# Wide-head cross attention: inverse sums as four columns spread by TensorE, second key operand filled by DMA, and the queries' second half read from PSUM

## Chip, cores and metric

The program runs on the 8 cores of one Trainium2 chip, the same program on each core with two of the 16 batches. The time is device microseconds of the slowest core.

## What is computed

A decoder of two layers on x (16 batches x 256 rows x 128). Each layer is a self-attention, a cross-attention to a context of 1601 rows, and a feed-forward part, each with a residual and a layer norm:

```
x = layernorm(x + L0_attn(x))                  # 16 heads of 8, rotary
x = layernorm(x + L0_xattn(x, ctx))            # 16 heads of 64  <- the change is here
x = layernorm(x + x @ W.T ...)                 # L0_ffn
x = layernorm(x + L1_attn(x))                  # 16 heads of 8
x = layernorm(x + L1_xattn(x, ctx, ctx))       # 16 heads of 8
x = layernorm(x + L1_ffn(x))                   # 8 experts
```

L0_xattn is: q = x Wq, k = ctx Wk, v = ctx Wv, split in 16 heads of 64; softmax(q k^T / 8) v for each head; the heads joined and multiplied by Wo, plus bo. Inputs and outputs are float32.

## The kernel before, in words

`decoder` runs five stages one after the other: `attention8` ("rope"), `wide_attention` (L0_xattn and L0_ffn), `attention8` ("chunked"), `attention8` ("cross") and `experts`. Each stage computes, beside its own work, what the next one needs. The change touches only `wide_attention` and the functions that make its operands.

**Groups.** Inside `wide_attention` a head pair is a group: p = 0 to 7 in batch b = 0 and 1, G = 8b + p, so 16 groups. HB = 2 heads of DQ = 64 share the 128 partitions. The keys' 1601 rows are KT = 13 tiles of 128. For each group and tile t:
- TensorE, `scoresT` (L1380, L1381): turned scores (keys on partitions, 256 queries of both heads) = K1 x Q1 + K2 x Q2. K1 holds, for head i, the high f16 half of the keys on that head's 64 partitions and the low half on the other 64; Q1 holds the high half of the queries on both. K2 holds the high half of the keys once more, with ones on two rows of the other half; Q2 has the low half of the queries and, on these rows, minus the row maximum.
- ScalarE, L1483: exponentials to one of 8 buffers P. GpSimd, L1546 and L1549: the sum of the 13 exponential tiles to acc (128 x 512). In the last two groups DVE sums every second tile (L1641, L1644) to acc_dve.
- TensorE, `weigh` (L1393): values x exponentials, f32, to psO. ScalarE copies psO to oT (`copy_out`, L1491).

**Units beside the tiles.** `units(p, b)` lists other work of a group; `share` cuts the list in 13 parts, one behind each tile, and each engine runs its own share of each unit in that order (`delayed` moves score chunks one place forward for DVE). The units are: "A", one of 16 score chunks of the group two ahead (TensorE L1359, then DVE takes the row maximum, L1581; two banks, so a third chunk waits for DVE); "MT", the row maxima turned (L1367) and copied to Q2 (L1599); "Q", "K", "V", "C", "X": projections of queries, keys (`wide_context`, L272, L300 on ScalarE, L324 on DVE) and values (L281, L304) for later groups; "C2", one of four column pieces of the next group's K1 copied to K2 by ScalarE (L1501, two instructions each); "FG", the end of the group before; and "EW", "EN", "FT", "FW", "FN", the output projection, norms and feed-forward of batch 0. Values are made in batch 0's groups 5 to 7 and batch 1's groups 0 to 3. All these units that need PSUM take turns in three shared banks.

**FG before the change.** TensorE multiplies a 128x64 tile of ones with acc (L1406), which puts each head's sum of exponentials on all its 64 partitions (128x256); DVE takes the reciprocal of all of it (L1606) into rsum and multiplies oT by it (L1608) into ON, the f32 input of the output projection "EW" (L1415).

**Queries.** `wide_operands`, unit "Q": ScalarE copies the high half (L380), DVE subtracts for the low half (L406) and copies the high half to the other 64 partitions from Q1 in SBUF (L407).

**Sync engine.** It loads this stage's weights and those of the next (`later.load`), then spreads the next stage's queries (`later.spread`).

## Time and profile before

| | us |
|---|---|
| time, median of 3 runs | 889.03 (887.49 to 889.76) |
| the profiled execution: its time | 887.22 |
| its span on the slowest core (core 1) | 885.4 |
| spans of the 8 cores | 882.5 to 885.4 |
| PE busy | 745.4 (84%) |
| DVE busy | 643.6 (73%) |
| ACT busy | 546.1 (62%) |
| POOL busy | 410.4 (46%) |
| first score chunk of `wide_attention` | 139.3 |
| first L1380 | 151.1 |
| last sum (L1406) | 511.7 |

PE is TensorE's matmul, PEld its weight load, which runs beside it; DVE is VectorE, ACT ScalarE, POOL GpSimd, SP the sync engine. An f32 matmul stands in the trace as two records. Durations of PE records contain the way through the array, so back-to-back records overlap: the distance from start to start is what a matmul costs.

### The profile page before, as it was taken

To read this page: it belongs to the slowest core of one execution; us is meant where nothing else is said; L and a number is where in the kernel's file an instruction comes from. 1 tells how busy PE (TensorE), PEld (TensorE's weight loads), DVE (VectorE), ACT (ScalarE), POOL (GpSimd) and SP (SyncE) were. 2 spreads that over 40 slices of the span, in tenths; PEclk is the share of its full clock that TensorE was granted. 3 is DMA by queue.
4 is the path that set the end of the run, shared out by engine and by line. 5 is a ranking of instruction groups with operands and counts; after the bars stand their busy time and mean duration, and the time that the engine had idled before them with its cause. 6 is when DMAs were issued, how large, how long until landed. Compare 5 with 4: busy or idle time off the path is not lost. (4 is left out here: it accounts for less than half of the span.)

```text
span 885.4 us, 16135 instructions; the slowest of 8 cores (882.5 to 885.4 us)
## 1 busy us (share of the span) xinstructions
PE 745.4 (84%) x5660; PEld 360.5 (41%) x5660; DVE 643.6 (73%) x1349; ACT 546.1 (62%) x1030; POOL 410.4 (46%) x353
## 2 busy tenths in 40 slices
PE   2677875898889999999979965895899999998795
PEld 1333431344444555655535643442233333332342
DVE  2666867788887888788875747886887888981334
ACT  2244672477778788688758401590277777677694
POOL 4613430566666666666667724643022226300363
PEclk9989995899999999999999986897599999999798
DMA  6010102000000000000000001100010002100000
GB/s 178 21 33 6 29 1 73 1 1 1 1 1 1 1 1 1 1 1 1 1 1 1 15 2 37 25 2 12 1 34 29 28 28 60 37 1 1 1 1 12
DMA packets 17518, 15.14 MB, mean 17 GB/s; under 512 B 4596, under 2 KB 13558, under 8 KB 17438
## 3 DMA queue, kind: packets, MB, share of 16 engines
q1 hardware_dynamic: 14800, 11.65, 4.7%
q10 hardware_dynamic: 2638, 2.46, 1.0%
q8 instruction: 45, 0.74, 0.3%
q14 instruction: 35, 0.29, 0.1%
HBM read 12.27 MB, written 0.26 MB: 14 GB/s over the span
## 5 line engine op out<-in xcount | busy, mean ns | idle before, releaser
L1549 POOL TENSOR_TENSOR wide_acc<-wide_acc,exps 128x512 f32<-128x512 f32 (+1 forms) x164 | 209.4, 1277 | 91.9 <-ACT exps L1483 79.8
L1024 ACT ACTIVATE exps<-banks 128x512 f32<-128x512 f32 (+1 forms) x272 | 154.7, 603 | 108.8 <-PE banks L936 106.8
L1581 DVE TENSOR_REDUCE wide_mpart<-banks 128x1 f32<-128x400 f32 (+1 forms) x256 | 138.6, 572 | 49.1 <-PE banks L1359 37.4
L1483 ACT ACTIVATE exps<-banks 128x512 f32<-128x512 f32 (+1 forms) x208 | 122.2, 597 | 71.6 <-PE banks L1381 59.9
L1113 DVE TENSOR_REDUCE cross_mpart<-banks 128x1 f32<-128x400 f32 (+1 forms) x256 | 132.3, 568 | 31.7 <-PE banks L913 28.1
L1393 PE MATMUL banks<-exps,values 128*64 128x256 f32 (+1 forms) x832 | 111.4, 392 | 0.0
L1359 PE MATMUL banks<-keys,wide_Q 128*128 128x400 f16 (+1 forms) x256 | 85.6, 356 | 28.6 <-DVE wide_mpart L1581 20.9
L1380 PE MATMUL banks<-wide_Q,keys 128*128 128x256 f16 (+1 forms) x416 | 103.5, 276 | 3.5 <-ACT exps L1483 1.9
L1381 PE MATMUL banks<-wide_Q,wide_whole 128*128 128x256 f16 (+1 forms) x416 | 103.3, 276 | 0.0
L913 PE MATMUL banks<-keys,queries_apart 128*128 128x400 f16 (+1 forms) x256 | 84.6, 365 | 12.7 <-PEq L866 8.6
L936 PE MATMUL banks<-queries_apart,keys 128*128 128x512 f16 (+1 forms) x208 | 79.8, 391 | 5.7 <-DVEq L1138 2.8
L480 POOL TENSOR_TENSOR keys<-cross_raw,cross_hi 128x512 f16<-128x512 f32 (+1 forms) x32 | 30.2, 946 | 115.6 <-ACT cross_hi L473 115.2
L324 DVE TENSOR_TENSOR keys<-banks,keys 64x512 f16<-64x512 f32 (+1 forms) x128 | 73.4, 573 | 13.1 <-ACTq L301 9.6
L300 ACT ACTIVATE keys<-banks 64x512 f16<-64x512 f32 (+1 forms) x128 | 63.9, 499 | 27.1 <-PE banks L272 25.6
L1501 ACT ACTIVATE wide_whole<-keys 64x512 f16<-64x512 f16 (+1 forms) x128 | 68.7, 537 | 6.8 <-PEq L866 4.1
L949 PE MATMUL banks<-exps,values 128*32 128x256 f32 (+1 forms) x832 | 67.5, 397 | 0.0
L1393 PEld LDWEIGHTS banks<-exps,values 128*64 128x64 f32 (+1 forms) x832 | 51.4, 136 | 36.6 <-issue 19.1
L1359 PEld LDWEIGHTS banks<-keys,wide_Q 128*128 128x128 f16 x256 | 23.7, 98 | 82.8 <-DVE wide_mpart L1581 56.5
L281 PE MATMUL banks<-wide_wv_parts,contextT 128*128 128x512 f16 (+1 forms) x156 | 44.2, 395 | 10.0 <-DVEq L1150 3.3
L1380 PEld LDWEIGHTS banks<-wide_Q,keys 128*128 128x128 f16 (+1 forms) x416 | 41.5, 100 | 25.4 <-ACT exps L1483 6.9
L913 PEld LDWEIGHTS banks<-keys,queries_apart 128*128 128x128 f16 x256 | 22.9, 99 | 70.5 <-DVE cross_mpart L1113 48.3
L1381 PEld LDWEIGHTS banks<-wide_Q,wide_whole 128*128 128x128 f16 (+1 forms) x416 | 41.5, 100 | 15.6 <-issue 0.5
(232 smaller groups left out, 1163.4 us busy)
## 6 DMA issues: line engine op xcount, KB each, us to landing
moe_whole<-in_moe_w SPq DMA_DIRECT2D x16, 256.0 KB, 3.2
wide_whole<-in_ctx ACTq DMA_DIRECT2D x1, 768.0 KB
wide_whole<-in_ctx SPq DMA_DIRECT2D x1, 768.0 KB
wide_whole<-in_wide_wk ACTq DMA_DIRECT2D x1, 512.0 KB, 5.9
wide_whole<-in_wide_wv ACTq DMA_DIRECT2D x1, 512.0 KB, 8.4
queries_apart<-room SPq DMA_DIRECT2D x32, 16.0 KB, 1.8
room<-in_wide_wq SPq DMA_DIRECT2D x1, 512.0 KB, 4.1
wide_wo<-in_wide_wo SPq DMA_DIRECT2D x1, 512.0 KB, 4.1
```

Source lines behind the costliest of these rows:

```text
L324: nc.vector.tensor_tensor(K1[o, u[1] % 4, i, a:z], M(b, u)[r, 0:z - a], K1[r, u[1] % 4, i, a:z], ALU.subtract)
L913: last = nc.tensor.matmul(out[:, 0:z - a], QZ[:, par, 4 * g + j, t * 128:t * 128 + 128], KO[:, par, g, a:z], start=True, stop=True, skip_g ...
L936: nc.tensor.matmul(psB[0:kn[kt], i], KO[:, par, g, kt * 128:kt * 128 + kn[kt]], QZ[:, par, 4 * g + 2 * i:4 * g + 2 * i + 2, :], start=True ...
L1024: nc.scalar.activation(P[0:kn[kt], (g * STEPS + s) % 8].rearrange("p j q -> p (j q)"), psB[0:kn[kt], s % 2], ACT.Exp, scale=SCALE).then_in ...
L1113: nc.vector.tensor_reduce(mpart[:, t, j, part:part + 1], k.ps[:, score_banks[ch % AB], 0:cuts[part + 1] - cuts[part]], AX.X, ALU.max).then ...
L1359: nc.tensor.matmul(k.ps[:, SCORE_BANKS[ch % AB], 0:z - a], Q1[:, p % 4, i, t * 128:t * 128 + 128], K1[:, p % 4, i, a:z], start=True, stop= ...
L1380: nc.tensor.matmul(out, K1[:, p % 4, i, ks], Q1[:, p % 4, i, :], start=True, stop=False, skip_group_check=True)
L1381: last = nc.tensor.matmul(out, K2[:, p % 2, i, ks], Q2[:, p % 4, i, :], start=False, stop=True, skip_group_check=True)
L1393: last = nc.tensor.matmul(psO[i * DQ:(i + 1) * DQ, 0:S], V[0:kn[t], t, (2 * p + i) * DQ:(2 * p + i + 1) * DQ], P[0:kn[t], (p * KT + t) % 8 ...
L1483: nc.scalar.activation(P[0:kn[t], (p * KT + t) % 8].rearrange("k i q -> k (i q)"), psB[0:kn[t], (p * KT + t) % 2], ACT.Exp, scale=SCALE).t ...
L1549: nc.gpsimd.tensor_tensor(out[0:kn[t]], out[0:kn[t]], exps_of(p, t)[0:kn[t]], ALU.add).then_inc(p_summed, 1)
L1581: nc.vector.tensor_reduce(mpart[:, t, 1 - i, part:part + 1], k.ps[:, SCORE_BANKS[ch % AB], 0:cuts[part + 1] - cuts[part]], AX.X, ALU.max). ...
```

## The change

Three edits, all for the 64-dimension heads.

1. Inverse sums. FG's matmuls now have a 128x128 slice of acc as the stationary operand and one column of ones as the moving one, so the sums come out as four columns (2 heads x 2 query tiles, queries on partitions). DVE takes the reciprocal of 128x4 into `turned`. A new unit "FR" follows, one unit later in the list: TensorE multiplies each column, broadcast to 64, with the identity, which spreads the inverse sums over each head's 64 partitions in a PSUM bank; DVE multiplies oT by that bank into ON. Who waited for FG's end (`copy_out`, "EW") now waits for FR's.
2. The copy of K1's high half to K2 is made by two DMAs a group on the sync engine's queue in place of eight ScalarE instructions, and the four "C2" units are gone. The first two groups' copies are issued ahead of the stage's weight loads, the others behind them and ahead of the spread.
3. DVE's copy of the queries' high half to the other 64 partitions reads the PSUM bank (f32) in place of Q1 (f16).

```diff
@@ wide_operands, dve_unit "Q"
-                nc.vector.tensor_copy(Q1[o, p % 4, i, :], Q1[r, p % 4, i, :])
+                nc.vector.tensor_copy(Q1[o, p % 4, i, :], M(b, u)[r, 0:S])
@@ wide_attention, units
         if not (first and p == 0):
-            u.insert(len(u) // 2, ("FG", p))
+            at = len(u) // 2
+            u[at:at] = [("FG", p)]
+            u[at + 2:at + 2] = [("FR", p)]
         if not (last and p == 7):
             u[2:2] = [("MT", p)]
-            for i in range(4):
-                u[3 + 3 * i:3 + 3 * i] = [("C2", p, i)]
...
-    post = mixed([("FG", 0)] + [u for e in ends for u in e], others[5:])
+    post = mixed([("FG", 0), ("FR", 0)] + [u for e in ends for u in e], others[5:])
@@ sync
+                def copy_high(G):
+
+                    b, p = G // NP, G % NP
+                    sp.wait_ge(made.hi_ready, b * 32 + p * 4 + 4)
+                    if G < 2:
+                        sp.wait_ge(k2_set, G + 1)
+                    if due((G - 1) * KT):
+                        sp.wait_ge(t_full, (G - 1) * KT)
+                    for i in range(HB):
+                        r = slice(i * DQ, (i + 1) * DQ)
+                        sp.dma_start(K2[r, p % 2, i, :], K1[r, p % 4, i, :]).then_inc(k2_ready[p % 2], 16)
+
+                for G in range(2):
+                    copy_high(G)
                 for t, src in loads:
                     sp.dma_start(t[:], src).then_inc(w_ld, 16)
                 later.load(sp)
+                for G in range(2, NB * NP):
+                    copy_high(G)
                 for g in range(later.groups):
                     later.spread(sp, 0, g)
@@ tensor, scoresT
-                        pe.wait_ge(k2_ready, G * 4 + 4)
+                        pe.wait_ge(k2_ready[p % 2], (G // 2 + 1) * 32)
@@ tensor, end
                         for i in range(HB):
-                            for a in parts:
-                                last = nc.tensor.matmul(M(b, u)[i * DQ:(i + 1) * DQ, 0:S], ones[:], a[:, (u[1] - 1) % 2, i * S:i * S + S],
-                                                        start=(a is acc), stop=(a is parts[-1]), skip_group_check=True)
+                            for t in range(QT):
+                                at = i * S + t * 128
+                                for a in parts:
+                                    last = nc.tensor.matmul(M(b, u)[:, i * QT + t:i * QT + t + 1], a[:, (u[1] - 1) % 2, at:at + 128], ones[:],
+                                                            start=(a is acc), stop=(a is parts[-1]), skip_group_check=True)
+                        last.then_inc(filled(b, u), 1)
+                    elif u[0] == "FR":
+                        pe.wait_ge(inverse_ready, G + 1)
+                        begin(pe, b, u)
+                        for t in range(QT):
+                            for i in range(HB):
+                                last = nc.tensor.matmul(M(b, u)[i * DQ:(i + 1) * DQ, t * 128:t * 128 + 128],
+                                                        turned[:, i, t:t + 1].to_broadcast([128, DQ]), ident[:],
+                                                        start=True, stop=True, skip_group_check=True)
                         last.then_inc(filled(b, u), 1)
@@ scalar: copy_high and the "C2" units are gone
@@ vector, end
                     if u[0] == "FG":
+                        take(dve, b, u)
+                        nc.vector.reciprocal(turned[:].rearrange("p i t -> p (i t)"), M(b, u)[:, 0:HB * QT]).then_inc(freed(b, u), 1)
+                        dve.drain().then_inc(inverse_ready, 1)
+                    elif u[0] == "FR":
                         dve.wait_ge(ot_ready, G + 1)
                         take(dve, b, u)
-                        nc.vector.reciprocal(rsum[:], M(b, u)[:, 0:S])
-                        dve.drain()
-                        nc.vector.tensor_tensor(ON[:, gp, :], oT[:], rsum[:], ALU.mult)
+                        nc.vector.tensor_tensor(ON[:, gp, :], oT[:], M(b, u)[:, 0:S], ALU.mult)
                         dve.drain().then_inc(freed(b, u), 1)
```

## Rows read from the trace of the kernel before

**Rows 1.** The page's first part: busy us, share of the span, instructions.

```profile
PE 745.4 (84%) x5660; PEld 360.5 (41%) x5660; DVE 643.6 (73%) x1349; ACT 546.1 (62%) x1030; POOL 410.4 (46%) x353
```

**Rows 2.** Busy time by stretch; the header names the columns, "x" counts instructions.

```profile
core 1: us, PE busy (x) PEld busy (x) DVE busy (x) ACT busy (x) POOL busy (x), PEclk, DMA share, GB/s
151.00:173.00 22.00, 17.66 (x93) 8.49 (x95) 15.82 (x33) 7.55 (x14) 10.12 (x8) 0.81 0.00 1
...
217.00:240.00 23.00, 20.62 (x148) 11.24 (x148) 19.38 (x37) 17.48 (x34) 15.77 (x13) 1.00 0.01 1
...
307.00:330.00 23.00, 22.71 (x159) 12.48 (x157) 20.46 (x36) 19.55 (x38) 15.89 (x13) 1.00 0.00 1
...
442.00:465.00 23.00, 17.92 (x127) 9.35 (x127) 18.53 (x34) 13.43 (x26) 15.06 (x13) 1.00 0.01 1
```

**Rows 3.** Waits from 151 to 513 us: us in total, times, longest us.

```profile
PEld banks L1359 <- DVE wide_mpart L1581: 49.2, 87, 2.0
PE banks L1359 <- DVE wide_mpart L1581: 19.5, 34, 1.8
PE banks L1380 <- ACT exps L1483: 1.9, 6, 0.6
```

**Rows 4.** Timeline of PE around one FG: start us, us, instructions merged by xcount.

```profile
325.49 0.27 PE L1381 MATMUL banks<-wide_Q,wide_whole 128*128 128x256 f16 x1
325.69 0.65 PE L1406 MATMUL banks<-wide_acc,wide_ones 128*64 128x256 f32 x4
326.27 0.34 PE L1359 MATMUL banks<-keys,wide_Q 128*128 128x401 f16 x1
326.45 0.27 PE L1380 MATMUL banks<-wide_Q,keys 128*128 128x256 f16 x1
```

**Rows 5.** DVE lines by source: ns min/median/max, first and last start; L1585 by line.

```profile
L1606 DVE RECIPROCAL wide_rsum<-banks x16: 1745/1747/1759, 190.2 to 513.0; 128x256 f32<-128x256 f32 x16
L1608 DVE TENSOR_TENSOR queries_apart<-wide_oT,wide_rsum x16: 424/726/1521, 192.0 to 514.8; 128x256 f32<-128x256 f32 x16
L406 DVE TENSOR_TENSOR wide_Q<-banks,wide_Q x32: 403/422/428, 131.6 to 436.2; 64x256 f16<-64x256 f32 x32
L1585 DVE TENSOR_REDUCE wide_mfull<-wide_mpart 128x4 f32<-128x16 f32 x15 | 2.5, 170 | 1.4
```

**Rows 6.** Weight loads of f32 operands by source, and L1415 in PE's timeline.

```profile
L1406 PEld LDWEIGHTS banks<-wide_acc,wide_ones x64: 132/134/137, 187.2 to 511.8; 128*64 128x64 f32 x64
L1415 PEld LDWEIGHTS banks<-wide_wo,queries_apart x64: 190/192/338, 360.0 to 520.2; 128*128 128x128 f32 x64
360.10 3.74 PE L1415 MATMUL banks<-wide_wo,queries_apart 128*128 128x128 f32 x32
```

**Rows 7.** PE's timeline where it stood idle behind FG's work on DVE.

```profile
193.43 0.34 PE L1359 MATMUL banks<-keys,wide_Q 128*128 128x400 f16 x1 [0.89 <-DVE wide_mpart L1581]
...
462.34 0.34 PE L1359 MATMUL banks<-keys,wide_Q 128*128 128x401 f16 x1 [1.09 <-DVE wide_mpart L1581]
```

**Rows 8.** Groups by line: xcount, busy us, mean ns, idle before.

```profile
L1501 ACT ACTIVATE wide_whole<-keys 64x512 f16<-64x512 f16 (+1 forms) x128 | 68.7, 537 | 6.8 <-PEq L866 4.1
...
L407 DVE COPY wide_Q<-wide_Q 64x256 f16<-64x256 f16 x26 | 15.6, 601 | 0.4
```

**Rows 9.** DMA issues: xcount, KB each, median us from issue to landing.

```profile
queries_apart<-room SPq DMA_DIRECT2D x32, 16.0 KB, 1.8
...
room<-in_chunked_wq SPq DMA_DIRECT2D x1, 256.0 KB, 4.2
```

**Rows 10.** PE's timeline at the stage's start and at its end.

```profile
150.00 0.39 PE L1367 MATMUL banks<-identity,wide_MX 128*128 128x128 f16 x2 [1.45 <-DVE wide_MX L1591]
151.11 0.39 PE L1380 MATMUL banks<-wide_Q,keys 128*128 128x256 f16 x1 [0.71 <-DVEq L1600]
...
511.73 0.66 PE L1406 MATMUL banks<-wide_acc,wide_ones 128*64 128x256 f32 x4 [0.74 <-POOL wide_acc L1549]
...
515.30 5.25 PE L1415 MATMUL banks<-wide_wo,queries_apart 128*128 128x128 f32 x32 [2.48 <-DVEq L1609]
```

More of the change, by code:

```diff
@@ L329, in wide_context @@
     made.load, made.load_next, made.load_weights = load, load_next, load_weights
-    made.K1, made.V, made.whole, made.wl_ready = K1, V, whole, wl_ready
+    made.K1, made.V, made.whole, made.wl_ready, made.hi_ready = K1, V, whole, wl_ready, hi_ready
     return made
@@ L412, in wide_operands @@
     made.K1, made.K2, made.Q1, made.Q2, made.V, made.k2_set, made.set_queries = context.K1, K2, Q1, Q2, context.V, k2_set, set_queries
+    made.hi_ready = context.hi_ready
     return made
@@ L1217, in wide_attention @@
     NK, DQ, NP, HB = NKC, 64, 8, 2
-    KT, kn, kcuts = CKT, CKN, CCUTS
+    KT, kn = CKT, CKN
     LAG = 2
@@ L1233, in wide_attention @@
     besides = {5: others[:1], 6: others[1:3], 7: others[3:5]}
-    NO_BANK = ("EN", "FN", "A", "C2")
+    NO_BANK = ("EN", "FN", "A")
     def units(p, b):
@@ L1321, in wide_attention @@
         mfull = sb("mfull", [128, QT, HB])
-        ones = sb("ones", [128, DQ])
+        ones = sb("ones", [128, 1])
         oT = sb("oT", [128, S])
-        rsum = sb("rsum", [128, S])
+        turned = sb("sums_inverse", [128, HB, QT])
         y = sb("y", [128, QT, 128])
@@ L1334, in wide_attention @@
         p_summed, d_summed = sem("exps_summed"), sem("exps_summed_by_vector")
-        mx_ready, ot_ready, k2_ready = sem("max_ready"), sem("oT_ready"), sem("k2_ready")
+        mx_ready, ot_ready, inverse_ready = sem("max_ready"), sem("oT_ready"), sem("sums_inverse_ready")
+        k2_ready = [sem(f"k2_ready{i}") for i in range(2)]
         x1_ready, x2_ready, ve_ready, rstd_ready = sem("x1_ready"), sem("x2_ready"), sem("var_ready"), sem("rstd_ready")
@@ L1404, in end @@
                         for i in range(HB):
-                            for a in parts:
-                                last = nc.tensor.matmul(M(b, u)[i * DQ:(i + 1) * DQ, 0:S], ones[:], a[:, (u[1] - 1) % 2, i * S:i * S + S],
-                                                        start=(a is acc), stop=(a is parts[-1]), skip_group_check=True)
+                            for t in range(QT):
[12 more added lines that the diff above has]
+                                                        start=True, stop=True, skip_group_check=True)
                         last.then_inc(filled(b, u), 1)
                     elif u[0] == "EW":
-                        after(pe, b, ("FG", 0))
+                        after(pe, b, ("FR", 0))
                         pe.wait_ge(w_ld, 16 * len(loads))
@@ L1443, in unit @@
                         max_rows(b, b * 8 + p + 1, u)
-                    elif u[0] in ("FG", "EW", "FT", "FW"):
+                    elif u[0] in ("FG", "FR", "EW", "FT", "FW"):
                         end(b, b * 8 + p - 1, u)
@@ L1489, in copy_out @@
                     if not (b == 0 and p == 1):
-                        after(act, b if p else b - 1, ("FG", (p - 1) % 8))
+                        after(act, b if p else b - 1, ("FR", (p - 1) % 8))
                     nc.scalar.activation(oT[:], psO[:, 0:S], ACT.Copy).then_inc(ot_ready, 1)
-                def copy_high(G, p, c):
-                    if due((G - 1) * KT):
-                        act.wait_ge(t_full, (G - 1) * KT)
-                    if G < 2 and c == 0:
-                        act.wait_ge(k2_set, G + 1)
-                    a, z = kcuts[c], kcuts[c + 1]
-                    for i in range(HB):
-                        r = slice(i * DQ, (i + 1) * DQ)
-                        last = nc.scalar.activation(K2[r, p % 2, i, a:z], K1[r, p % 4, i, a:z], ACT.Copy)
-                    last.then_inc(k2_ready, 1)
                 def unit(b, u):
@@ L1511, in unit @@
                         made.act(act, b, u)
-                for c in range(4):
-                    copy_high(0, 0, c)
                 def body(b):
@@ L1523, in body @@
                             for u in share(us, t):
-                                if u[0] == "C2":
-                                    copy_high(b * 8 + p + 1, (p + 1) % 8, u[2])
-                                else:
-                                    unit(b, u)
+                                unit(b, u)
                 over_batches(body)
@@ L1652, in unit @@
                         add_max(b, (p + 1) % 8, u)
-                    elif u[0] in ("FG", "EW", "EN", "FW", "FN"):
+                    elif u[0] in ("FG", "FR", "EW", "EN", "FW", "FN"):
                         end(b, b - 1, b * 8 + p - 1, (p - 1) % 8, u)
-                    elif u[0] not in ("C2", "FT"):
+                    elif u[0] != "FT":
                         made.dve(dve, b, u)
```

## Prediction, written before the changed kernel was run

> **What bounds the kernel now.** Read first the busy times of the whole span: PE is busy 84% of it, DVE 73%, ACT 62%, POOL 46% [rows 1]. That only says which engine to follow. The change touches one stage, the cross attention with 64-dimension heads, from about 139 to 531 us. So read the busy times by stretch [rows 2]. The stage is made of 16 head-pair groups ("groups" below; 8 for each of the two batches), some 22 us each. The reader should see three kinds of stretch. In 217:240 (groups that also project keys, but no values) PE is busy 20.62 of 23 us, DVE 19.38 and ACT 17.48: no engine is full, PE is close. In 307:330 (groups that project keys and values) PE is busy 22.71 of 23 us: full. In 442:465 (the last groups with score chunks) PE is busy only 17.92, DVE 18.53. The granted clock is 1.00 in these three.
>
> Next, who stops PE. In the list of waits [rows 3], the score matmul L1359 waits for the row-maximum reduction L1581 on DVE 34 times, 19.5 us, and the turned scores L1380 for the exponentials on ACT 6 times, 1.9 us. These idle times start at the modelled end of a matmul, 0.16 us after the next could have started: L1359 is shown with 0.34 us, while the next instruction starts 0.18 us after it [rows 4]. So the real stops are 19.5 + 34 x 0.16 = 24.9 us for DVE and 1.9 + 6 x 0.16 = 2.9 us for ACT, 27.8 us in a stage of 360. PE's loader is shown waiting for L1581 87 times, 49.2 us [rows 3]; many of those waits are covered by a matmul still running. PE's own work is the floor, and these stops lie on top. Anything that adds PE work costs in full in a full group, and nothing where PE would have stood waiting.
>
> **The change, part by part.** It moves work off DVE and ACT and puts some on PE.
>
> (a) *Inverse sums, DVE side.* Removed for each group: the reciprocal over 128x256, 1.747 us, and a multiply of two SBUF operands with a median of 0.726 us (0.424 to 1.521) [rows 5]. Added: a reciprocal of 128x4. No row shows one; the nearest small instruction is L1585 with 0.170 us [rows 5], and I take 0.17 (from 0.15 to 0.4). The multiply now has one operand in PSUM, like L406 with 0.422 us [rows 5]; I take 0.42. One more drain and semaphore step I put at 0.1. Saved: 1.75 + 0.73 - 0.17 - 0.42 - 0.1 = 1.8 us of DVE a group. The multiply's spread from 0.424 to 1.521 us says that it sometimes waits for something; the Trainium skill ("SBUF — State Buffer", Who interferes with whom) says that a DVE instruction with two SBUF inputs contends with a GpSimd instruction that reads SBUF, and one with a single SBUF input does not. By that, the new multiply is always the short one.
>
> (b) *Inverse sums, PE side.* Now FG is two f32 matmuls, four records, which take 0.58 us from the start of L1406 to the next start, after a lead-in of 0.20 us against the 0.27 - 0.16 = 0.11 of an f16 matmul [rows 4]. The new FG has four f32 matmuls (eight records) that each load a full 128x128 stationary operand and stream one column. Its price is that of the loads: a load is shown with 134 ns for 64 f32 columns (L1406) and 190 ns for 128 (L1415), so 64 columns more cost 0.056 us and 128 cost 0.112; and L1415, which loads 128 f32 columns for every record, runs 32 records in 3.74 us, (3.74 - 0.16) / 32 = 0.112 each [rows 6]. So 8 x 0.112 = 0.90 us. Bounds: 0.45 if loads go twice as fast, as in the f16 records of L1367 (0.39 us for two at half clock [rows 10]); 8 x 0.19 = 1.5 if nothing overlaps. The Trainium skill ("TensorE: Matmul & The Clock Gate", LDWEIGHTS) gives a load time of columns / 1.2 ns, and a fast load only for 128 columns that aren't FP32; the two rows above agree (56 ns for 64 columns).
> The new FR has four matmuls, 64 columns loaded and 128 streamed: half the columns of the old FG's records at 0.58 / 4 = 0.145 each [rows 4], so 8 x 0.073 = 0.58 us; at worst L1415's pace, 0.90 us. With one more lead-in of 0.09: added are 0.90 + 0.58 + 0.09 - 0.58 = 1.0 us of PE a group, bounds 0.5 and 1.9. There are 14 such ends inside the stage. The 15th and 16th sum two accumulators, so FG there has 16 records x 0.112 = 1.8 against 1.15 us; with FR the 15th is 1.3 us more, and the 16th is costed in (f). On PE: 14 x 1.0 + 1.3 = 15.3 us, bounds 8 and 28.
>
> (c) *Second key operand by transfer.* Off ACT go 128 copies at a mean of 537 ns [rows 8], 8 a group, 4.3 us of its 17.5. Put on SP's queue are 32 transfers of 64 partitions x 3,202 bytes, 205 KB each. No transfer from SBUF to SBUF of this size stands in the trace; 16 KB ones take 1.8 us and 256 KB from memory 4.2 us [rows 9]. I take 3 to 4.5 us. The condition for them is the one the copies had (the scores of two groups earlier are done), so they start a group ahead, 22 us before the first reader, and the latency is hidden; were that cover gone, a group would wait its 4 us. The queue's order: the first two transfers go ahead of the weight loads of this stage, with operands already there; the other 14 pairs are queued behind the loads and in front of the later queries' spread, which comes after the stage's last group anyway. Direct gain: ACT's 2.9 us of stops.
>
> (d) *Queries' second half from PSUM.* Each of two copies a group: before, f16 from SBUF, a mean of 0.601 us [rows 8]; after, f32 from PSUM. The nearest row is L406, f32 from PSUM and the same 64x256, with 0.422 [rows 5]. I take 0.4: saved 0.2 each, 0.4 us a group, bounds 0 and 0.6.
>
> (e) *Order.* With the four copy units gone from the list that is cut over 13 steps, the others slide. The max-row transpose MT of batch 1's seventh group falls into the last step, so the next group's first matmul stands right behind it. The start of the stage shows this distance: MT at 150.00, first L1380 at 151.11 [rows 10], 1.1 us, which I charge once. In the first group MT comes later, which may take a short stop off; I count nothing.
>
> (f) *The end of the stage.* The last sum is a chain: old FG at 511.73, L1415 at 515.30, 3.6 us [rows 10]. New: 1.8 for FG, 0.2 + 0.2 to and through the small reciprocal, 0.1 + 0.2 across, FR 0.6 + 0.2, multiply 0.42 and 0.2 across: 3.9. I charge 0.4.
>
> **Where relief lands.** Six of the 34 DVE stops stand right behind the reciprocal and its multiply: the first with 0.89 in the second group and the last with 1.09 in the fourteenth [rows 7], the four between them 0.90 to 1.77, 6.85 us in all; with 6 x 0.16 they are 7.8 us and should go. In the full groups there is none there, since keys and values give PE other work. Of the other 28 stops, about 17 us, some 5 us are in 151:173, where two groups' score chunks run together (PE stands idle 22 - 17.66 = 4.3 us there, without the 0.16 at each stop [rows 2]) and little changes. Of the remaining 12.5 I take 8 as absorbed: DVE is 2.2 of some 19 us a group lighter, and FR itself is work for PE while it would stand. In sum: removed 7.8 (FG) + 2.9 (ACT) + 8 = 18.7 us; added 15.3 + 1.1 + 0.4 = 16.8; net about -2 us. The 87 - 34 waits of the loader that show no idle matmul time still delay some matmul by a few hundredths each; if half of them go, that is 1 to 2 us more. I take -4. The profiled execution, span 885.4 and time 887.2, so becomes 883; it lies 1.8 under the median of 889.0, and the forecast for the median is 885.
>
> **Rivals.** *Elastic relief.* All stops outside the first group go (24.9 + 2.9 - 5 = 23 us, and 2 more of the loader's) and PE's price is in its lower half (11 us, with 1.5 for (e) and (f)): -12, about 877. For it: DVE busy 19.38 of 23 falls to 17, ACT to 13, so PE alone is near its limit. Against: the order of the score chunks, of which two often stand together, stays.
> *PE pays in full (slower).* TensorE becomes the bound in all groups: the full-width f32 loads cost 1.4 us a group rather than 1.0 (14 x 1.4 + 1.7 = 21.3 us), and only stops with a direct cause go, 7.8 + 2.9 + 4 = 14.7. With 1.5 for (e) and (f) that is 21.3 + 1.5 - 14.7 = +8; with 1.2 us a group +5. I take 894. It decides from the point where the PE work added in a group is more than the waits removed there; for it speaks 307:330, where PE is busy 22.71 of 23 and nearly no DVE stop is left to pay.
> *The two cancel:* within 2.7 us of 889. Both sums are near 17 us, so this is quite possible.
> *A late transfer, or a PE stop at FR for the reciprocal.* FR stands one unit and up to four score chunks behind FG, over 3 us, and DVE answers in 0.2 to 1.5 us; the transfer has 22 us. If DVE lags by 2 us more, each group pays about 1 us: 900.
> *It doesn't do what it says:* copies from PSUM may be as slow as before (0.6). That costs 0.4 us of DVE a group and no more than 2 us in all; it stays within the cases above.
>
> **Chances.** Forecast (882 to 888) 0.40, three quarters of it faster; elastic 0.21; cancel 0.18; PE pays in full 0.17; late 0.04. A difference under 0.3% (2.7 us) can hardly be told from no change. So faster 0.30 + 0.21 = 0.51, same 0.10 + 0.18 = 0.28, slower 0.21. The range leaves out 900 and the outer half of elastic and of slower: 875 to 893.5.
>
> **What would show it.** DVE's busy time in the stage falls by some 35 us, ACT's by 65 us, PE's rises by 12 to 18 us, if the prices are right. The step from FG's first record to the next instruction is near 0.9 us, that of FR near 0.6. The stops behind FG in the second to fifth group disappear. In stretches such as 307:330, group length grows from 22.2 us by up to 0.5; in those such as 217:240 it shrinks by about 1. The forecast is wrong if full-width loads cost over 1.4 us a group, if PE waits for the reciprocal before FR, or if the loss of DVE and ACT work lets the stops in all groups vanish.

## The result and the profile after

The changed kernel takes 892.73 us (median of 7 runs), the kernel before 888.44 in the same series: a ratio of 1.0052, 95% interval 1.0038 to 1.0066. (Every ratio in this text leaves out the executions in which the cores of a die ran at a lower clock, so it is not exactly the quotient of the two medians.) It is 0.5% slower, 4.3 us, where 885 had been forecast. The profiled execution took 892.3 us with a span of 890.5.

Busy time of the whole span, to be read against [rows 1]:

```profile
PE 754.5 (85%) x5860; PEld 382.1 (43%) x5860; DVE 610.1 (69%) x1349; ACT 480.8 (54%) x902; POOL 409.5 (46%) x353
```

DVE lost 33.5 us (35 forecast), ACT 65.3 (65 forecast), PE gained 9.1 (12 to 18 forecast). The work moved as intended, and the kernel became slower all the same. By stretch, the same four stretches as in [rows 2]:

```profile
core 7: us, PE busy (x) PEld busy (x) DVE busy (x) ACT busy (x) POOL busy (x), PEclk, DMA share, GB/s
151.00:173.00 22.00, 18.49 (x104) 9.12 (x104) 15.12 (x31) 6.73 (x12) 11.38 (x9) 0.84 0.00 1
217.00:240.00 23.00, 20.07 (x152) 11.86 (x151) 16.36 (x36) 12.47 (x25) 14.93 (x13) 1.00 0.08 20
307.00:330.00 23.00, 23.00 (x171) 13.65 (x168) 17.41 (x38) 15.34 (x30) 15.81 (x14) 1.00 0.08 19
442.00:465.00 23.00, 21.27 (x140) 12.31 (x139) 14.11 (x31) 10.54 (x20) 12.88 (x11) 0.86 0.07 19
```

In 217:240 PE is busy 20.07 us where it was 20.62, with more work to do in each group: it stands idle 2.9 us, although DVE fell to 16.36 and ACT to 12.47. In 307:330 it is full, as before. In 442:465 the granted clock is 0.86, which was 1.00. The list of waits from 151 to 513 us, against [rows 3]:

```profile
PEld banks L1377 <- DVE wide_mpart L1593: 35.1, 45, 1.9
...
PE banks L1377 <- DVE wide_mpart L1593: 20.0, 31, 1.5
```

L1377 is the score matmul that was L1359, L1593 the row-maximum reduction that was L1581. The stops by ACT are gone from the list, but those by DVE are 31 times and 20.0 us where 34 times and 19.5 us stood. So it has to be found where these new stops are. No engine is shown waiting for a transfer of the second key operand in this list.

The prices themselves, by source line (against [rows 5]) and on PE's timeline (against [rows 4]):

```profile
L1617 DVE RECIPROCAL wide_sums_inverse<-banks x16: 172/172/183, 190.9 to 518.4; 128x4 f32<-128x4 f32 x16
...
L1622 DVE TENSOR_TENSOR queries_apart<-wide_oT,banks x16: 407/422/423, 197.1 to 519.5; 128x256 f32<-128x256 f32 x16
...
L407 DVE CAST wide_Q<-banks x32: 417/422/427, 131.0 to 440.6; 64x256 f16<-64x256 f32 x32
```

```profile
327.32 0.95 PE L1426 MATMUL banks<-wide_ones,wide_acc 128*128 128x1 f32 x8
328.13 0.27 PE L1398 MATMUL banks<-wide_Q,keys 128*128 128x256 f16 x1
...
331.37 0.66 PE L1434 MATMUL banks<-identity,wide_sums_inverse 128*64 128x128 f32 x8
331.96 0.28 PE L1398 MATMUL banks<-wide_Q,keys 128*128 128x256 f16 x1
```

FG takes 328.13 - 327.32 = 0.81 us here, in a group that makes keys and values, and 0.91 in groups 2 to 5, where another instruction stands behind it (0.90 forecast); FR takes 0.59 in both (0.58 forecast). The transfers, on the page's list of DMA issues (against [rows 9]), land in 3.1 us (3 to 4.5 forecast):

```profile
wide_whole<-keys SPq DMA_DIRECT2D x32, 200.1 KB, 3.1
```

**Where the time went.** Each group has 26 matmuls of the turned scores' first line (L1380 before, L1398 after). The start of every 26th gives the length of each group. For the third group on core 0, kernel before and then kernel after, PE's timeline:

```profile
200.67 0.27 PE L1380 MATMUL banks<-wide_Q,keys 128*128 128x256 f16 x1
...
223.02 0.27 PE L1380 MATMUL banks<-wide_Q,keys 128*128 128x256 f16 x1
```

```profile
202.33 0.27 PE L1398 MATMUL banks<-wide_Q,keys 128*128 128x256 f16 x1
...
225.58 0.27 PE L1398 MATMUL banks<-wide_Q,keys 128*128 128x256 f16 x1
```

22.35 us became 23.25. Worked out in this way from the profiled executions for every group and core, as medians over the eight cores (group 16 runs to its last such matmul, "tail" from there to the first output matmul, the L1415 of [rows 10]); the experiments below are in the same table. Group 1 is the first of batch 0, group 9 the first of batch 1. Groups 2 to 5 project keys but no values.

| kernel | 1 | 2-5 | 6 | 7-12 | 13 | 14 | 15 | 16 | tail |
|---|---|---|---|---|---|---|---|---|---|
| before | 27.8 | 88.6 | 24.8 | 137.6 | 24.3 | 19.7 | 17.7 | 14.9 | 8.2 |
| after | 26.8 | 93.3 | 23.4 | 138.2 | 23.8 | 20.8 | 16.5 | 16.2 | 9.6 |
| e1_after_spaced | 25.9 | 85.0 | 24.6 | 139.5 | 24.0 | 19.1 | 16.8 | 16.2 | 9.7 |
| e2_transfers_packed | 27.3 | 88.7 | 23.6 | 136.8 | 25.2 | 19.3 | 15.5 | 14.9 | 8.5 |
| e3_transfers_spaced | 27.8 | 87.6 | 24.3 | 136.6 | 23.4 | 20.5 | 16.0 | 14.9 | 8.0 |
| e4_sums_alone | 27.8 | 88.0 | 25.1 | 140.6 | 24.4 | 20.6 | 18.7 | 16.2 | 9.0 |
| e5_queries_alone | 25.9 | 88.8 | 23.5 | 136.8 | 24.0 | 19.7 | 17.7 | 14.9 | 8.2 |
| e6_transfers_queries | 25.9 | 87.7 | 23.8 | 136.0 | 23.0 | 20.5 | 16.0 | 14.9 | 8.0 |
| e7_spaced_2_to_5 | 25.6 | 85.0 | 23.6 | 138.2 | 23.8 | 19.3 | 16.5 | 16.2 | 10.1 |
| e8_columns_in_five | 25.9 | 85.0 | 23.8 | 136.0 | 23.0 | 21.5 | 15.6 | 14.9 | 8.1 |
| e9_last_order | 26.2 | 93.3 | 23.4 | 138.2 | 23.8 | 20.7 | 16.5 | 16.2 | 8.7 |
| e10_key_work_short | 26.2 | 89.6 | 23.4 | 138.2 | 23.8 | 20.8 | 16.5 | 16.2 | 9.9 |
| e11_columns_in_four | 25.9 | 85.0 | 23.8 | 136.0 | 23.0 | 20.5 | 16.0 | 14.9 | 8.1 |

After minus before: groups 2 to 5 make +4.7 us, against -4 forecast. The others nearly cancel: group 1 -1.0, group 6 -1.4, groups 7 to 12 +0.6, groups 13 to 15 -0.6, group 16 +1.3, the tail +1.4. Groups 2 to 5 are the question. (Groups 1 and 14 also follow TensorE's granted clock, which on some cores falls for a few us there; see e5 and the last section.)

**The new stop.** PE and DVE of core 0 in the third group of the changed kernel:

```profile
209.32 0.33 PE L1377 MATMUL banks<-keys,wide_Q 128*128 128x400 f16 x1
211.19 0.34 PE L1377 MATMUL banks<-keys,wide_Q 128*128 128x400 f16 x1 [1.54 <-DVE wide_mpart L1593]
...
225.40 0.34 PE L1377 MATMUL banks<-keys,wide_Q 128*128 128x401 f16 x1 [0.90 <-DVE wide_mpart L1593]
```

```profile
207.96 1.06 DVE L1593 TENSOR_REDUCE wide_mpart<-banks 128x1 f32<-128x400 f32 x2
209.05 1.39 DVE L324 TENSOR_TENSOR keys<-banks,keys 64x512 f16<-64x512 f32 x2
210.56 1.06 DVE L1593 TENSOR_REDUCE wide_mpart<-banks 128x1 f32<-128x401 f32 x2
...
223.26 1.39 DVE L324 TENSOR_TENSOR keys<-banks,keys 64x512 f16<-64x512 f32 x2 [0.58 <-ACTq L301]
```

A score chunk at 209.32 fills the last free score bank. The next has to wait for a row maximum, but VectorE first does 1.39 us of key work (L324), which its queue holds ahead of the maxima. PE stands 1.54 us. The same stop comes once in each of groups 2 to 5 (at 234.45 in the next). A second one, 0.90 us at 225.40, stands at each group's end, again behind key work; with two shorter ones the stops over 0.15 us make 2.9 us in each of groups 3 to 5, and made 2.1 to 2.4 in the kernel before. The stops right behind the old reciprocal, which the forecast took as gone (0.89 us in group 2 [rows 7]), are gone from groups 2 to 5; new ones took their place. So these groups have more stops than before and TensorE's added work besides. The first new stop stands where the key work, the max-row transpose MT and a pair of chunks meet, and that is a matter of the list of units, which the change had altered. The list of groups 2 to 5, cut over its 13 steps ("A" a score chunk, "K" a piece of key work, "Q" the queries, "|" the end of a step):

```
before    Q A|K0 A|MT A|A C2|A FG|A A|K1 A|C2 A|A K2|A K3|A A|C2 A|C2 A A
after     Q|A A|K0 A|A MT|A A|FG A|A|K1 A|A FR|A A|K2 A|A K3|A A
with C2   Q A|K0 A|MT A|A C2|A FG|A K1|A A C2|A FR|A K2|A A|C2 A|K3 A|C2 A A
```

The four copy units C2 had held places in the list. With them gone and FR added, the pairs of chunks behind K0 and MT moved together. The third line is the changed kernel with four empty units C2 at the old places: they do nothing on any engine and only space the list.

### The profile page after: what moved, and what is told of

The parts are those of the page before. It is cut to its first block and busy times, and to the rows that moved or that the text cites. A ratio compares the mean times of both kernels' runs of the same rounds, so it can differ in the third digit from the quotient of the medians.

```text
span 890.4 us, 16472 instructions; the slowest of 8 cores (885.0 to 890.5 us)
## 1 busy us (share of the span) xinstructions
PE 754.5 (85%) x5860; PEld 382.1 (43%) x5860; DVE 610.1 (69%) x1349; ACT 480.8 (54%) x902; POOL 409.5 (46%) x353
## 5 line engine op out<-in xcount | busy, mean ns | idle before, releaser
L1593 DVE TENSOR_REDUCE wide_mpart<-banks 128x1 f32<-128x400 f32 (+1 forms) x256 | 140.8, 572 | 75.6 <-PE banks L1377 63.1
L1377 PE MATMUL banks<-keys,wide_Q 128*128 128x400 f16 (+1 forms) x256 | 84.8, 355 | 27.9 <-DVE wide_mpart L1593 21.4
L1398 PE MATMUL banks<-wide_Q,keys 128*128 128x256 f16 (+1 forms) x416 | 103.4, 276 | 0.7 <-DVEq L1612 0.7
L324 DVE TENSOR_TENSOR keys<-banks,keys 64x512 f16<-64x512 f32 (+1 forms) x128 | 73.4, 574 | 19.6 <-ACTq L301 16.3
L1411 PEld LDWEIGHTS banks<-exps,values 128*64 128x64 f32 (+1 forms) x832 | 51.5, 137 | 36.5 <-issue 19.1
L1377 PEld LDWEIGHTS banks<-keys,wide_Q 128*128 128x128 f16 x256 | 24.2, 100 | 75.4 <-DVE wide_mpart L1593 41.8
L1398 PEld LDWEIGHTS banks<-wide_Q,keys 128*128 128x128 f16 (+1 forms) x416 | 42.3, 102 | 18.3 <-ACT exps L1512 3.5
L304 ACT ACTIVATE values<-banks 128x512 f32<-128x512 f32 (+1 forms) x52 | 30.9, 596 | 27.9 <-PE banks L281 27.6
```

Source lines behind the costliest of these rows:

```text
L324: nc.vector.tensor_tensor(K1[o, u[1] % 4, i, a:z], M(b, u)[r, 0:z - a], K1[r, u[1] % 4, i, a:z], ALU.subtract)
L1377: nc.tensor.matmul(k.ps[:, SCORE_BANKS[ch % AB], 0:z - a], Q1[:, p % 4, i, t * 128:t * 128 + 128], K1[:, p % 4, i, a:z], start=True, stop= ...
L1398: nc.tensor.matmul(out, K1[:, p % 4, i, ks], Q1[:, p % 4, i, :], start=True, stop=False, skip_group_check=True)
L1411: last = nc.tensor.matmul(psO[i * DQ:(i + 1) * DQ, 0:S], V[0:kn[t], t, (2 * p + i) * DQ:(2 * p + i + 1) * DQ], P[0:kn[t], (p * KT + t) % 8 ...
L1593: nc.vector.tensor_reduce(mpart[:, t, 1 - i, part:part + 1], k.ps[:, SCORE_BANKS[ch % AB], 0:cuts[part + 1] - cuts[part]], AX.X, ALU.max). ...
```

## The experiments

Two theories go by letters in the expectations. **O (order):** the slowdown comes from the list, which without the copy units sets chunks close behind each other and behind key work. **P (price):** TensorE's added work costs in full in most groups, whatever the order. The diffs are against the changed kernel unless the text says otherwise. Each ratio is to the kernel before, timed again beside the experiment; its median there was 887.5 to 888.2 us.

**e1: the change with its list spaced as before.**

```diff
-    NO_BANK = ("EN", "FN", "A")
+    NO_BANK = ("EN", "FN", "A", "C2")
...
             u[2:2] = [("MT", p)]
+            for i in range(4):
+                u[3 + 3 * i:3 + 3 * i] = [("C2", p, i)]
```

> The changed kernel with four units that do nothing put back in each group's list where the key-copy units had stood, so that the score chunks keep their old distances; nothing else differs. Theory O (order: without these units the chunks crowd in front of VectorE's key work, and TensorE waits there): groups 2 to 5 of batch 0, 23.2 to 23.6 us in the changed kernel, fall to 22.3 or less, the stops of 1.54 us vanish, and the time falls by 4 to 7 us below the changed kernel, to 886 to 889. Theory P (price: the 0.9 us of added TensorE work a group is simply paid, wherever the chunks stand): groups 2 to 5 stay at 23 us or more and the time stays within 1 us of 892.7.

Measured: 886.36 us, ratio to before 0.9982 (0.997 to 0.9993). Groups 2 to 5 take 85.0 us instead of 93.3. The waits of this kernel, slowest core:

```profile
PEld banks L1379 <- DVE wide_mpart L1595: 24.4, 49, 1.2
...
PE banks L1379 <- DVE wide_mpart L1595: 7.8, 17, 0.9
```

From 31 stops and 20.0 us to 17 and 7.8, with every operation of the change in place. For groups 2 to 5 P falls: TensorE does all the added work here, and they are 3.6 us shorter than before. For the rest of the stage this run does not refute it: e6 below, which is this kernel with the old sums, is 4.3 us faster. But in groups 11 and 12 the same spacing costs (23.7 and 23.6 us against 22.8 each in the changed kernel, and 22.2 each in e6), at another meeting of chunk and key work: on core 0 a chunk of the next group waits for the key work at the end of the list.

```profile
378.78 0.33 PE L1379 MATMUL banks<-keys,wide_Q 128*128 128x400 f16 x1 [1.40 <-DVEq L325]
```

**e2 and e3: the transfers alone, without and with the empty units.** The old sums and the old queries' copy stand; in e2 the copy units are simply gone, e3 has e1's edit besides.

```diff
-            at = len(u) // 2
-            u[at:at] = [("FG", p)]
-            u[at + 2:at + 2] = [("FR", p)]
+            u.insert(len(u) // 2, ("FG", p))
...
-                nc.vector.tensor_copy(Q1[o, p % 4, i, :], M(b, u)[r, 0:S])
+                nc.vector.tensor_copy(Q1[o, p % 4, i, :], Q1[r, p % 4, i, :])
```

> Part 2 alone: the key copies by transfers and their four units gone from the list; sums and queries as before. O: groups 2 to 5 grow from 22.2 us to 23 or more though TensorE has no new work, and the time is 1 to 5 us above before, the ScalarE relief of some 3 us included. P: groups 2 to 5 stay at 22.2 us or below and the time falls 2 to 4 us below before, by ScalarE's stops alone.

> Part 2 alone, with the four empty units kept in the list. Both theories: ScalarE's direct stops go (2.9 us before), groups 2 to 5 stay at 22.2 us, the time is 2 to 4 us below before. O says that this is 3 to 7 us faster than the same kernel without the empty units; P says that the two are equal within 1 us.

Measured: e2 885.11 us, ratio 0.9966 (0.9954 to 0.9978); e3 884.4, ratio 0.9956 (0.9942 to 0.997). The transfers are worth some 0.4%, and the missing units alone do no harm: groups 2 to 5 take 88.7 us in e2, 87.6 in e3. So O, worded as "without the units the chunks crowd", falls as well. It takes both, the units gone and FR added, to make the order of the changed kernel.

**e4: the column sums alone,** on the kernel before: ScalarE's copies and their units stand.

```diff
-            u.insert(len(u) // 2, ("FG", p))
+            at = len(u) // 2
+            u[at:at] = [("FG", p)]
+            u[at + 2:at + 2] = [("FR", p)]
...
-                        nc.vector.reciprocal(rsum[:], M(b, u)[:, 0:S])
-                        dve.drain()
-                        nc.vector.tensor_tensor(ON[:, gp, :], oT[:], rsum[:], ALU.mult)
+                        nc.vector.tensor_tensor(ON[:, gp, :], oT[:], M(b, u)[:, 0:S], ALU.mult)
```

> Part 1 alone: sums as four columns spread by TensorE; key copies stay on ScalarE with their units, queries as before. O: the stops behind the old reciprocal go (7.8 us in six places) and pay for half of the 15 us of new TensorE work; groups 2 to 5 stay within 0.4 us of 22.2; the full groups gain 0.5 to 0.9 us each; the time is 2 to 5 us above before. P: every group is 0.9 us longer, the time is 10 us or more above before.

Measured: 892.97 us, ratio 1.0058 (1.0044 to 1.0071). The sums alone are the part that costs. Groups 2 to 5 gain 0.6 us; groups 7 to 12 lose 3.0, all of it in groups 11 and 12 (24.0 each, 22.5 before), as in e1; groups 7 to 9 stay at 22.2 us, where they were within 0.2, so TensorE's added 0.8 us is absorbed there. Groups 14 and 15 lose 1.9 and the end (group 16 and tail) 2.1. Of its expectations, O's for groups 2 to 5 and for the time came true; that the full groups would each grow by 0.5 to 0.9 us did not.

**e5 and e6: the queries' half alone, and with the transfers.** e5 is one line on the kernel before, e6 the same line on e3.

```diff
-                nc.vector.tensor_copy(Q1[o, p % 4, i, :], Q1[r, p % 4, i, :])
+                nc.vector.tensor_copy(Q1[o, p % 4, i, :], M(b, u)[r, 0:S])
```

> Part 3 alone: the copies of the queries' high half read the PSUM bank; the rest as before. O: VectorE is 0.4 us a group lighter and the order stays, so some of the stops behind these copies shrink: 0 to 2 us below before. P (only TensorE's work counts): equal to before within 1 us. Both: the copy takes 0.42 us where it took 0.22 to 1.13.

> Parts 2 and 3 with the four empty units kept, the sums as before: what the change is worth without its first part. O: 0 to 2 us below part 2 alone with the empty units (884.4 us), 882 to 884. P: 884 to 885.

Measured: e5 884.59 us, ratio 0.997 (0.996 to 0.998); e6 882.03, ratio 0.9931 (0.9914 to 0.9947). One line of 32 instructions gives 0.3%, more than either theory had expected, and it adds to the gain of the transfers. By group the gain lies in groups 1 (27.8 to 25.9 us), 6 (24.8 to 23.5) and 7 to 12 (0.8). That of group 1 goes with the granted clock. Core 0, kernel before and then e5:

```profile
165.00:175.00 10.00, 7.89 (x44) 3.51 (x42) 7.94 (x16) 5.02 (x9) 5.11 (x5) 0.83 0.00 0
```

```profile
165.00:175.00 10.00, 8.06 (x55) 3.83 (x51) 7.39 (x16) 6.91 (x13) 5.94 (x6) 1.00 0.00 0
```

In the kernel before, the clock falls to 0.5 for 3.4 us near 168 on all eight cores, in e5 on one, while on another the low stretch at the stage's start lasts longer; these two take 28.2 us for group 1, the other six 25.9. In the changed kernel it falls there on five cores (26.8 to 27.7 us) and not on three (25.6). Whether the new copies keep the clock up, no run shows.

**e7: the empty units in groups 2 to 5 only.**

```diff
+            for i in range(4 if first and 1 <= p <= 4 else 0):
+                u[3 + 3 * i:3 + 3 * i] = [("C2", p, i)]
```

> The changed kernel with the four empty units put back in groups 2 to 5 of batch 0 alone. O: these four groups fall from 23.3 to 21.3 us, 8 us in all; batch 1's groups 2 and 3 stay at 22.8, where the empty units in every group gave 23.7; the time is 884 to 886, below the 886.4 of the empty units everywhere. If instead a stop that is pushed out of these groups comes back later in the chain, the groups behind them grow and the time stays at 888 or more.

What it says of batch 1's groups 2 and 3 means the third and fourth of that batch, groups 11 and 12 of the table. Measured: 883.9 us, ratio 0.9955 (0.9942 to 0.9969), 8.8 us less than the changed kernel. Four empty units in four groups out of 16 turn +0.5% into -0.45%: groups 2 to 5 give back 8.3 us, and groups 7 to 12 stay as in the changed kernel.

**e10: the stop's supposed cause shortened.** If VectorE's key work in front of the maxima makes the stop, less key work makes it shorter in the same order. The first 512 columns' low half is worked out for 64 columns only, in batch 0.

```diff
             a, z = CCUTS[u[2]], CCUTS[u[2] + 1]
+            if b == 0 and u[2] == 0:
+                z = a + 64
```

> The changed kernel; for the keys made during batch 0, VectorE's subtraction for the low half of the first 512 columns (two instructions of 0.69 us a group) is left out but for 64 columns, so the scores lack that part. TensorE, ScalarE and the order stay. If the stop of 1.54 us behind MT in groups 2 to 5 is VectorE's key work in front of the row maxima that TensorE waits for (O), it shrinks to 0.3 to 0.6 and these groups fall from 23.3 to 22.4 or less. If TensorE waits there for a bank, for ScalarE or is simply full (P), the stop and 23.3 us stay.

Measured: 888.46 us, ratio 1.0006 (0.9997 to 1.0015). The two instructions of key work and the stop behind them, core 0, DVE and then PE:

```profile
205.22 0.46 DVE L326 TENSOR_TENSOR keys<-banks,keys 64x64 f16<-64x64 f32 x2
```

```profile
205.50 0.33 PE L1379 MATMUL banks<-keys,wide_Q 128*128 128x400 f16 x1
206.44 0.34 PE L1379 MATMUL banks<-keys,wide_Q 128*128 128x400 f16 x1 [0.60 <-DVE wide_mpart L1595]
```

1.39 us of work became 0.46, and the stop went from 1.54 to 0.60: the 0.93 us taken away there come back as 0.94. Groups 3 to 5 go from 23.2 or 23.3 to 22.3 us. So the cause of this stop is shown: it is the key work ahead of the maxima. It is not the whole loss: groups 2 to 5 get back 3.7 of the 8.3 us that e7 gives them. The 0.90 us stop at the group's end, behind key work that was not shortened, stays; that it and the short ones come of the order is shown by e7, where one stop of 0.45 us a group is left on core 0, but no run takes them apart.

**e9: the order at the very end.** In the changed kernel a value unit of the later stage stands between FR and the output matmuls; here FR follows FG directly.

```diff
-    post = mixed([("FG", 0), ("FR", 0)] + [u for e in ends for u in e], others[5:])
+    post = mixed([("FG", 0)] + [u for e in ends for u in e], others[5:])
+    post[post.index(("FG", 0)) + 1:post.index(("FG", 0)) + 1] = [("FR", 0)]
```

> The changed kernel with only the order behind the last group altered: the second value unit of the next stage (64 records of TensorE) again stands behind the output projection instead of between the spread and the projection. Theory T (this unit, not the sums themselves, makes most of the longer end): from the last scores to the projection 8.6 to 8.9 us instead of 9.6, and the time falls by 0.5 to 1 us below the changed kernel. Rival: the 16 records of the sums make it, and the 9.6 us stay.

The changed kernel's end on core 0, PE and DVE together, where FG, FR and the value unit's 64 records (L613) run one after the other:

```profile
514.05 0.38 PE L1426 MATMUL banks<-wide_ones,wide_acc 128*128 128x1 f32 x2 [0.86 <-POOL wide_acc L1561]
...
516.04 0.18 DVE L1617 RECIPROCAL wide_sums_inverse<-banks 128x4 f32<-128x4 f32 x1 [1.75 <-PE banks L1426]
...
516.32 0.66 PE L1434 MATMUL banks<-identity,wide_sums_inverse 128*64 128x128 f32 x8 [0.32 <-DVEq L1618]
...
516.91 1.94 PE L613 MATMUL banks<-room 128*32 128x64 f32 x64
...
518.77 4.55 PE L1444 MATMUL banks<-wide_wo,queries_apart 128*128 128x128 f32 x32
```

518.77 - 514.05 = 4.7 us for the chain, 3.6 before [rows 10]; the multiply was done at 517.5, and the output matmuls waited for the value unit's 1.94 us. In e9, PE:

```profile
513.33 0.38 PE L1427 MATMUL banks<-wide_ones,wide_acc 128*128 128x1 f32 x2 [0.86 <-POOL wide_acc L1562]
...
515.59 1.12 PE L1435 MATMUL banks<-identity,wide_sums_inverse 128*64 128x128 f32 x8 [0.32 <-DVEq L1619]
517.33 4.00 PE L1445 MATMUL banks<-wide_wo,queries_apart 128*128 128x128 f32 x17 [0.62 <-DVEq L1624]
```

The chain takes 517.33 - 513.33 = 4.0 us. The tail fell from 9.6 to 8.7 us, as theory T had it, but the time did not move, which it had not expected: 892.77 us, ratio 1.0055 (1.0038 to 1.0072). Two things can have eaten the gain, and no run separates them. The value unit is work of the later stage that has to be done in any case. And the granted clock is lower here; FR is shown with 1.12 us here and with 0.66 in the changed kernel. Over 515 to 525 us, core 0 of the changed kernel and then of e9:

```profile
515.00:525.00 10.00, 8.44 (x117) 7.77 (x117) 2.95 (x7) 0.60 (x1) 1.32 (x1) 0.83 0.00 0
```

```profile
515.00:525.00 10.00, 8.60 (x107) 7.83 (x106) 1.78 (x6) 0.00 (x0) 0.61 (x1) 0.66 0.00 0
```

**e8 and e11: the column sums only where they pay.** All three parts with the empty units, the column sums in groups 2 to 5 (and in group 14, e8), the old sums in all others. ("Group 6 of batch 1" in the expectations is group 14.)

```diff
+    COLUMNS = [(0, 1), (0, 2), (0, 3), (0, 4), (1, 5)]
...
+            if (b, p) in COLUMNS:
+                u[at:at] = [("FG", p)]
+                u[at + 2:at + 2] = [("FR", p)]
+            else:
+                u[at:at] = [("FR", p)]
```

> All three parts and the empty units, but the sums as four columns only in groups 2 to 5 of batch 0 and group 6 of batch 1, where the last comparison showed them worth 0.7 and 1.4 us a group; the old matmul with ones and the long reciprocal in all others and at the end. O: groups 2 to 5 at 21.3 us, the full groups and the end as in part 2 alone (end 8.0 us from the last scores to the output projection); 879 to 882 us. If TensorE's added work counts everywhere (P), it is no faster than parts 2 and 3 without the first, 883 to 885.

> As the version with the columns in five groups (881.0 us), but group 6 of batch 1 has the old sums again. The granted clock fell on all eight cores in front of that group there (445 to 455 us) and on none where the old sums stood. If the column matmuls of that group bring it about, no core falls now and groups 5 to 7 of batch 1 take 23.0, 20.5 and 16.0 us as in parts 2 and 3 alone: 879 to 881 us. If the fall has another cause, it is seen again.

Measured: e8 881.01 us, ratio 0.9912 (0.9896 to 0.9929); e11, whose list of groups lacks (1, 5), 879.16, ratio 0.9899 (0.9886 to 0.9913). e11 is the best version: 1.0% under the kernel before, 1.5% under the changed one. Against e6, which has no column sums, the column sums in four groups gain 2.9 us; in all groups (e1) they cost 4.3. In its page's first line PE is busy as little as before [rows 1], and DVE and ACT are lighter:

```profile
PE 744.9 (85%) x5708; PEld 365.8 (42%) x5708; DVE 630.9 (72%) x1349; ACT 478.8 (55%) x902; POOL 410.5 (47%) x353
```

Both times are as expected, but e8 was to gain 1.4 us in group 14 and lost 1.0 there: 21.5 us against 20.5 in e6 and e11. It is the group in which the granted clock fell in e8 (last section).

## Why the prediction missed

It forecast a gain of 4 us and a loss of 4.3 came; the 892.73 us lies inside the range of 875 to 893.5, close to its upper end.

**(a), VectorE's saving: right.** The small reciprocal took 0.172 us (0.17 forecast), the multiply 0.422 (0.42).

**(b), TensorE's price: right, or a little oversized.** FG 0.81 to 0.91 us and FR 0.59, against 0.90 and 0.58; with the old FG's 0.58 taken off, 0.8 to 0.9 us a group were added, where 1.0 had been charged. The span's busy time of PE rose by 9.1 us, less than the 12 to 18 forecast; in full stretches such as 307:330, where it was 22.71 of 23 us before, it had no room to rise. Eight loads of 128 f32 columns in 0.81 us are 0.101 each. The Trainium skill ("TensorE: Matmul & The Clock Gate", LDWEIGHTS) gives columns / 1.2 ns, which is 107 ns for 128 columns; the trace agrees within 6%.

**(c), transfers: right.** 3.1 us to land, nothing is shown waiting for one, TensorE's stops by ACT are gone; alone they give 0.3% to 0.4% (e2, e3).

**(d), the queries' copy: the duration right, its worth undersized.** 0.422 us came for the 0.4 taken. The sum had given it 0.4 us of VectorE a group and no term of its own; alone it gave 0.3% (e5), in part by group 1, where the granted clock differs too.

**(e), Order: the step that failed.** The prediction said that without the copy units "the others slide", followed that to one place, MT of batch 1's seventh group, charged 1.1 us once, and counted nothing else. That one place was misread as well: on core 0 the last MT (L1385) starts at 486.4 and the next group's first L1398 at 493.1, 6.7 us later, so the 1.1 us did not come. It never wrote down the new list of groups 2 to 5, although the four units and FR were in the diff. There the new order makes a stop of 1.54 us and smaller ones in each group. The ordering costs 8.3 us in groups 2 to 5 (93.3 against e7's 85.0), and with the forecast's other terms left as they were this turns -4 into +4. With the old spacing in every group (e1) the whole change takes 886.36 us, inside the 882 to 888 of the forecast.

**Where relief lands: right in size, once the order is kept.** It took the six stops behind the long reciprocal and 8 us more as gone. In the changed kernel the total hardly moved (19.5 to 20.0 us). In e1, with the old spacing, it fell by 11.7 us to 7.8, or by 14.4 with 0.16 us more for each stop, as the forecast's 15.8 counts them; and groups 2 to 5 shrank by 3.6 us, with 1 us each forecast. The full groups were forecast at up to 0.5 us more each; 0.6 us for six of them came.

**(f), the end: undersized.** Group 16's +1.3 us was in the sum. For the tail, 0.4 us was charged and 1.4 came. The working followed the chain FG, reciprocal, FR, multiply, and its 3.9 us for it are close to e9's 4.0; it missed the value unit that now stood between FR and the output matmuls, 0.9 us of the tail by e9.

**The rivals.** "PE pays in full" had the right sign and nearly the right size (+5 to +8) for a wrong reason: its premise, full-width loads of 1.4 us a group, is refuted by FG's 0.81 to 0.91 us. There is something in it all the same. With the four empty units in both, the kernel with column sums in every group takes 4.3 us more than the one with the old sums (e1 against e6): it gains in groups 2 to 5 and 14, and loses in groups 7 to 12 (139.5 against 136.0), in group 16 (16.2 against 14.9) and in the tail (9.7 against 8.0). Of the 3.5 us in groups 7 to 12, 2.9 lie in groups 11 and 12, with their stops behind key work; how much of the whole is price and how much order, no run separates. "Elastic relief" (877) came closer to what the operations can give in a good order: the best version, e11, lies at 879, though with the column sums in four groups only. That FR waits for the reciprocal, or PE for a transfer, did not happen inside the stage.

## What to carry to other kernels

When a unit is taken out of a list that is cut into equal steps, or one is put in, write the new list out and read it beside the old one: an operation that costs nothing can be holding the spacing, and its loss can cost more than the operation saved (8.3 us here). Ask of each pair of producers that now stands together which work of the next engine lies queued ahead of what frees their buffer. And a step that trades VectorE for TensorE belongs only in the groups where TensorE has room; with the other two parts and the same spacing it gave 1.0% chosen by group (e11), 0.7% used nowhere (e6) and 0.2% used everywhere (e1).

## What the runs showed that was not expected

**A copy between SBUF operands that takes up to five times as long.** L407 in the kernel before, by source line, and one of them in core 0's timeline:

```profile
L407 DVE COPY wide_Q<-wide_Q x32: 219/222/1126, 132.0 to 436.6; 64x256 f16<-64x256 f16 x32
```

```profile
294.85 1.32 POOL L1546 TENSOR_TENSOR wide_acc<-exps 128x512 f32<-128x512 f32 x1 [1.32 <-ACT exps L1483]
...
295.50 0.75 DVE L407 COPY wide_Q<-wide_Q 64x256 f16<-64x256 f16 x1
```

GpSimd's addition ends at 296.17 and the copy at 296.25. So it is with all the long ones: on each of the eight cores 14 of the 32 copies take over 0.3 us, in all 14 a GpSimd addition was running when the copy started, and the copy ended 0.08 to 0.09 us after the addition. Of the 18 short ones, one started during an addition.

Read from PSUM it takes 417 to 427 ns every time (the line of the changed kernel above, and the same in e5). The median is slower, the spread is gone, and the kernel gained 0.3% (e5, with the reserve made there). The Trainium skill ("SBUF — State Buffer", Who interferes with whom) says that a VectorE copy that can use both port pairs contends with GpSimd, the one that comes later being blocked, while an instruction with at most one SBUF input, outside those modes, does not; the 219 to 1126 ns before and the 417 to 427 after agree. The multiply, 424 to 1521 ns with two SBUF inputs [rows 5] and 407 to 423 with one, agrees with what the prediction cites of the same section.

**The clock.** On six of the eight cores of the changed kernel the granted clock fell to 0.5, TensorE's 1.2 GHz level, at the start of group 14. Core 7, the 5 us in which the fall begins and the next 5:

```profile
455.00:460.00 5.00, 3.58 (x26) 2.63 (x24) 3.51 (x10) 1.81 (x5) 2.52 (x2) 0.84 0.32 82
460.00:465.00 5.00, 5.00 (x22) 2.44 (x21) 1.23 (x3) 1.23 (x3) 1.26 (x1) 0.50 0.00 0
```

Core 0, same kernel, no fall:

```profile
455.00:460.00 5.00, 3.57 (x32) 2.33 (x28) 3.98 (x10) 2.23 (x5) 2.58 (x3) 1.00 0.32 82
460.00:465.00 5.00, 4.87 (x38) 2.65 (x37) 2.10 (x5) 2.17 (x4) 3.03 (x3) 1.00 0.00 0
```

TensorE was busy nearly the same on both in the first 5 us (3.58 and 3.57 us), of which core 7's already hold the beginning of the fall (0.84). Group 14 then took 22.2 us on core 7 and 19.3 on core 0. The fall came on all eight cores in e4, e8 and e10, on five in e9, on one in e1, and near this place on none before or in e2, e3, e5, e6, e7 and e11. The fall and the column sums in group 14 go together in e8, whose mean over 445 to 450 us on core 0 is

```profile
445.00:450.00 5.00, 4.87 (x27) 2.37 (x26) 0.93 (x3) 1.58 (x3) 1.29 (x2) 0.66 0.00 0
```

and not in e11, which differs from e8 in that group alone. But e7 has the column sums there without a fall, and e1 with it on one core only (21.8 us for group 14, 19.0 to 19.1 on the other seven), so they are not enough by themselves. What decides it stays open. Nor does the fall explain the whole result: core 2 of the changed kernel had none and ran 890.4 us, as long as the slowest.
